# Keys written straight into the scores' operand, key and value projection in three products, another static order

**Profile.** How to read it: one execution, slowest core, us unless ns; L and a number is a source line. 1 busy time by engine, 2 the same in 40 slices (tenths; PEclk the granted TensorE clock), 3 DMA queues, 4 the chain that set the end, 5 groups by cost and what they waited for, 6 DMA issues and landing times.

```text
span 356.0 us, 6208 instructions; the slowest of 8 cores (350.4 to 356.0 us)
## 1 busy us (share of the span) xinstructions
PE 327.5 (92%) x2112; PEld 222.8 (63%) x2112; DVE 264.7 (74%) x791; ACT 185.7 (52%) x475; POOL 82.0 (23%) x114
## 2 busy tenths in 40 slices
PE   0499999799999999999999999999999999999992
PEld 0388846573554575766835545476468888888881
DVE  0649699787999995999899949479337875764184
ACT  1645211268793995876697987675356232221000
POOL 0000006211020330440182553474030022220000
PEclk9999965956999999999999999999999999999997
DMA  7997499405416143656565391203083333200032
GB/s 177 299 359 228 114 189 179 167 15 76 125 70 94 59 69 58 196 92 138 204 91 210 119 150 34 93 3 126 25 308 91 133 120 106 71 3 0 0 120 118
DMA packets 16840, 42.95 MB, mean 121 GB/s; under 512 B 3988, under 2 KB 4372, under 8 KB 16808
## 3 DMA queue, kind: packets, MB, share of 16 engines
q1 hardware_dynamic: 16472, 42.14, 43.5%
q0 software_dynamic: 336, 0.41, 0.8%
HBM read 29.32 MB, written 6.35 MB: 100 GB/s over the span
## 4 chain that ended last, share of the span: by engine, by line
PE 75%; DMA 10%; ACT 5%; DVE 5%; issue 2%; SPq 1%; POOL 1%; DVEq 0%; ACTq 0%
PE ps L841 12%; PE ps L785 12%; PE ps L754 12%; PE ps L700 10%; PE ps L731 9%; PE ps L767 7%; PE ps L770 7%; DMA w_raw<-wq 5%; ACT probs L880 3%; PE ps L687 2%; PE ps L818 2%; DMA qs<-xo 2%; DMA qs<-c_qrows 1%; DMA wst<-wf 1%; PE ps L830 1%
## 5 line engine op out<-in xcount | busy, mean ns | idle before, releaser
L1033 DVE CUSTOM_DVE_ANT_0 unused<-ps,distance 128x256 bf16<-128x256 f32 (+2 forms) x192 | 103.1, 598 | 16.4 <-PE ps L731 15.9
L880 ACT ACTIVATE probs<-ps 128x512 f32<-128x512 f32 (+7 forms) x256 | 90.5, 420 | 40.2 <-PE ps L754 37.3
L731 PE MATMUL ps<-ks,qs 96*128 96x256 f32 (+2 forms) x192 | 76.2, 424 | 5.0 <-DVE mxf L1033 2.1
L754 PE MATMUL ps<-qs,ks 116*128 116x512 f32 (+4 forms) x176 | 70.9, 420 | 2.4 <-ACT probs L880 1.8
L700 PE MATMUL ps<-xw,wqs 128*128 128x512 f32 x192 | 51.6, 410 | 13.6 <-DVE xw L1008 13.6
L731 PEld LDWEIGHTS ps<-ks,qs 96*128 96x128 f32 x192 | 38.9, 206 | 23.3 <-DVE mx L1033 11.7
L754 PEld LDWEIGHTS ps<-qs,ks 116*128 116x128 f32 x176 | 34.2, 197 | 27.2 <-ACT probs L880 21.6
L700 PEld LDWEIGHTS ps<-xw,wqs 128*128 128x128 f32 x192 | 37.7, 200 | 20.9 <-DVE xw L1008 13.6
L1260 POOL TENSOR_SCALAR_AFFINE_SELECT probs<-probs 128x256 f32<-128x256 f32 x64 | 29.4, 474 | 77.8 <-ACT probs L880 77.6
L767 PE MATMUL ps<-probs,v 128*32 128x64 f32 (+7 forms) x512 | 43.9, 416 | 0.0
L770 PE MATMUL ps<-probs,ones 128*32 128x64 f32 (+7 forms) x512 | 42.2, 406 | 0.0
(11 more groups left out here) (123 smaller groups left out, 419.3 us busy)
## 6 DMA issues: line engine op xcount, KB each, us to landing
wst<-wf SPq DMA_DIRECT2D x13, 512.0 KB, 5.7
qs<-xo SPq DMA_DIRECT2D x18, 256.0 KB, 5.6
w_raw<-wq SPq DMA_DIRECT2D x8, 512.0 KB, 8.5
wf_d<-wst SPq DMA_DIRECT2D x8, 512.0 KB, 3.7
w_raw<-wo SPq DMA_DIRECT2D x8, 512.0 KB, 4.1
w_raw<-wf_d SPq DMA_DIRECT2D x8, 512.0 KB, 3.8
probs<-x_own SPq DMA_DIRECT2D x4, 512.0 KB, 8.2
probs<-x_other SPq DMA_DIRECT2D x4, 512.0 KB, 11.2
```

The costliest lines, as they stand in the source:

```text
L731: nc.tensor.matmul(mx_ps[use_of(g, m) % MXB][:, 0:keys], qs[0:3 * D, g % 2, h, q * P:(q + 1) * P], ks[0:3 * D, k0:k0 + keys], start=True, ...
L754: nc.tensor.matmul(o, ks[0:KR, n * P:(n + 1) * P], qs[0:KR, t % 2, h:h + heads, STEP * n:TQ], start=True, stop=True).then_inc(sc_done, 1)
L880: nc.scalar.activation(prob(n)[:, h, :], sc_ps[(t * SC + i) % SCB][:, at_col:at_col + N], ACT.Exp, scale=SLOPE[t * HPG + h]).then_inc(exp_ ...
L1033: nc.vector.tensor_tensor_reduce(out=unused[:, m % 2, 0:keys], in0=mx_ps[use % MXB][:, 0:keys], in1=distance[:, d0:d0 + keys], scale=1.0, ...
```

**Starting point.**

- time, median of 3 runs: 360.54 us (359.83 to 360.82)
- the profiled execution: 357.73 us, span 356.0 us on its slowest core, core 2
- mean granted clock, core 2: 0.956
- TensorE matmuls busy: 327.5 us, 92% of the span
- VectorE busy: 264.7 us, 74%
- ScalarE busy: 185.7 us, 52%
- TensorE busy from 0 to 20 us: 6.35 us
- TensorE busy from 100 to 140 us: 39.62 us, clock 1.00
- TensorE busy from 300 to 340 us: 40.00 us, clock 1.00

**Computes.**

```python
def attention(hidden_states, Wqkv, Wo):             # 4 x 1024 x 1024, 32 heads of 32, one key and value head
    qkv = hidden_states @ Wqkv
    q = qkv[..., :nH * d].reshape(B, S, nH, d)
    k = qkv[..., nH * d:nH * d + d]
    v = qkv[..., nH * d + d:]
    scores = jnp.einsum('bqhd,bkd->bhqk', q, k) * scale
    scores = jnp.where(causal[None, None], scores + alibi[None], NEG_INF)
    probs = jax.nn.softmax(scores, axis=-1)
    attn = jnp.einsum('bhqk,bkd->bqhd', probs, v).reshape(B, S, H)
    return attn @ Wo
...
x = _layernorm(x + attention(x, Wqkv, Wo))
x = _layernorm(x + jnp.einsum('bsd,od->bso', x, quantize_dequantize(weight)) + bias)   # groups of 128, 4 bits
```

**Modification.** The key and value weights stay side by side, but each matmul now takes 64 columns: high by high, high by low and low by high, three for each tile of 128 contracted rows, accumulated in one place; low by low is left out. So the two parts need no addition. ScalarE casts the keys' high half from the PSUM bank straight into rows 0 to 31 of `ks` and copies it to rows 64 to 95, VectorE subtracts it from the bank into rows 32 to 63 and copies the values. The staging tiles and the transfers `put_keys` are gone. All numbers in `TIMES` are new. Read as lists: the loads were in the order own tokens 0 and 1, query weights 0, own 2 and 3, other 0, query weights 1, ..., key and value weights; they are now query weights 0, key and value weights, own 0 and 1, identity, own 2, ... . On TensorE the fourth projection is now interleaved with the pieces of the first group, where it stood whole ahead of them. The load of query weights 4 stood behind `load_w` 3 and 4 and the transfers of the keys; it now stands between `load_w` 3 and 4.

```diff
     "SP": {
-        "load_wkv": {None: (2.030506, 0.064831)},
+        "load_wkv": {None: (-24.290521, 0.559196)},
...
-        "load_own": {0: (-36.338543, 5.342868), 1: (-30.706059, 8), 2: (-10.838386, 0.970528), 3: (-9.176673, 4.403723)},
-        "load_other": {0: (-8.807556, 0.050439), 1: (5.999138, 0.702044), 2: (7.328877, 8), 3: (11.985163, 0.120466)},
-        "put_keys": {0: (22.15237, 0.036396), 1: (30.521591, 2.502515), 2: (44.276598, 0.336373)},
+        "load_own": {0: (-22.786032, 0.02121), 1: (-20.532733, 0.260955), 2: (-6.387405, 3.840932), 3: (-5.12326, 1.235327)},
+        "load_other": {0: (-4.154005, 0.190744), 1: (-3.458401, 0.42869), 2: (2.679843, 0.257431), 3: (11.971003, 0.736514)},
         "load_wq": {
-            0: (-15.048754, 0.443676), 1: (-6.692574, 0.23251), 2: (5.798383, 0.054045), 3: (15.078117, 0.25575),
-            4: (60.140091, 5.515653), 5: (78.818976, 0.801319), 6: (95.223984, 5.710185), 7: (101.441238, 0.038795),
+            0: (-24.341837, 0.214037), 1: (-2.568794, 0.321913), 2: (7.272257, 0.328293), 3: (17.249925, 0.029865),
+            4: (21.857635, 0.037539), 5: (32.371437, 0.192743), 6: (55.81367, 0.299426), 7: (61.549728, 0.051168),
...
     "PE": {
-        "project_kv": {0: (-22.421974, 3.617821), 1: (4.44801, 7.606243)},
+        "project_kv": {0: (-17.921045, 0.520833), 1: (-8.373041, 0.194096)},
         "project": {
-            0: (-32.557576, 0.043851), 1: (-16.75716, 0.615728), 2: (7.030702, 1.403732), 3: (11.659785, 0.492028),
+            0: (-25.578116, 0.104761), 1: (-12.426301, 0.078854), 2: (-1.525462, 0.172898), 3: (2.483369, 0.650505),
...
         "piece": {
-            0: (18.568028, 1.403169), 1: (37.769391, 1.207359), 2: (45.877115, 1.16543), 3: (69.39939, 0.71507),
+            0: (2.497953, 0.752034), 1: (15.085892, 1.222156), 2: (25.303312, 0.815859), 3: (34.332894, 0.719678),
...
@@ -470,8 +468,7 @@
         stage_wkv = probs[:, 2 * KT * CH:2 * KT * CH + KT * 2 * D].rearrange("p (k c) -> p k c", c=2 * D)
 
         flat = at[:, :, :].rearrange("p g q -> p (g q)")
-        kv, vt = flat[0:2 * D, 0:S], flat[0:D, S:2 * S]
-        k_hi, k_lo = (flat[0:D, (2 + n) * S:(3 + n) * S].bitcast(f32r) for n in range(2))
+        vt = flat[0:D, 0:S]
 
         wo_hi, wo_lo = xo, xw
         wf_hi = [wf_hi_0, xo[:, 0, :, :]]
@@ -497,8 +494,8 @@
         x_hi, x_lo = sem("x_hi"), sem("x_lo")
         wq_in, wq_hi, wq_lo = [sem(f"wq_in{n}") for n in range(2)], sem("wq_hi"), sem("wq_lo")
         ones_set = sem("ones_set")
-        kv_done, kv_part, k_sum, k_hi_done, k_lo_done, k_in = (sem(n) for n in ("kv_done", "kv_part", "k_sum", "k_hi_done", "k_lo_done", "k_in"))
-        v_sum, v_turned, v_set = sem("v_sum"), sem("v_turned"), sem("v_set")
+        kv_done, k_hi_done, k_lo_done = sem("kv_done"), sem("k_hi_done"), sem("k_lo_done")
+        v_out, v_turned, v_set = sem("v_out"), sem("v_turned"), sem("v_set")
         q_done, q_hi, q_lo, q_in = sem("q_done"), sem("q_hi"), sem("q_lo"), [sem(f"q_in{n}") for n in range(2)]
         mx_done, mx_taken, mx_joined, mx_turned, mxt_done, mxt_steps = (sem(n) for n in ("mx_done", "mx_taken", "mx_joined", "mx_turned", "mxt_done", "mxt_steps"))
         neg_in = [sem(f"neg_in{n}") for n in range(2)]
@@ -627,14 +624,8 @@
             def load_distance():
                 sp.dma_start(distance[:, :], distance_h).then_inc(distance_in, 16)
 
-            def put_keys(n):
-                row, half, done = ((0, k_hi, k_hi_done), (2 * D, k_hi, k_hi_done), (D, k_lo, k_lo_done))[n]
-                sp.wait_ge(done, HV)
-                sp.dma_start(raw(ks[row:row + D, :]), raw(half)).then_inc(k_in, 16)
-
             items = [(-4, load_wkv), (-2.9, load_qscale), (-2.75, load_ident), (-2.7, load_distance)]
             items += [(-3.9 + 0.1 * c, load_own, c) for c in range(XC)] + [(-3.4 + 0.1 * c, load_other, c) for c in range(XC)]
-            items += [(-2.2 + 0.02 * n, put_keys, n) for n in range(3)]
             items += [(-3.5, load_wq, 0), (-2.95, load_wq, 1), (-2.1, put_queries, 0)]
             items += [(t_project(g, KT) + 0.12, put_queries, g) for g in range(1, NG)]
             items += [(t_turn(g) + 0.05, put_maxima, g) for g in range(NG)]
@@ -683,8 +674,9 @@
                     pe.wait_ge(wkv_lo, 1)
                 if k % KX == 0:
                     pe.wait_ge(x_lo, half * XC + k // KX + 1)
-                for n in range(2):
-                    last = nc.tensor.matmul(kv_ps[half][:, :], wkvs[:, k, :], src[:, n, k, :], start=(k == 0 and n == 0), stop=(k == KT - 1 and n == 1))
+                for n, (a, b) in enumerate(((0, 0), (0, 1), (1, 0))):
+                    last = nc.tensor.matmul(kv_ps[half][0:2 * D, :], wkvs[:, k, a * 2 * D:(a + 1) * 2 * D], src[:, b, k, :],
+                                            start=(k == 0 and n == 0), stop=(k == KT - 1 and n == 2))
                 if k == KT - 1:
                     last.then_inc(kv_done, 1)
 
@@ -703,7 +695,7 @@
 
             def turn_values():
                 pe.wait_ge(ident_in, 16)
-                pe.wait_ge(v_sum, 2)
+                pe.wait_ge(v_out, 2)
                 for n in range(KB):
                     last = nc.tensor.transpose(vt_ps[:, n * D:(n + 1) * D], vt[:, n * P:(n + 1) * P], ident[0:D, 0:D])
                 last.then_inc(v_turned, 1)
@@ -726,7 +718,8 @@
                 if m == 0:
                     pe.wait_ge(q_in[g % 2], 16 * 3 * (g // 2 + 1))
                     if g == 0:
-                        pe.wait_ge(k_in, 48)
+                        pe.wait_ge(k_hi_done, 2 * HV)
+                        pe.wait_ge(k_lo_done, HV)
                 bank_free(g, m)
                 nc.tensor.matmul(mx_ps[use_of(g, m) % MXB][:, 0:keys], qs[0:3 * D, g % 2, h, q * P:(q + 1) * P], ks[0:3 * D, k0:k0 + keys],
                                  start=True, stop=True).then_inc(mx_done, 1)
@@ -912,13 +907,13 @@
 
             mine = lambda a, half: a.rearrange("c (j s) -> c j s", s=SPLIT)[:, :, 1 - half]
 
-            def kv_low_part(half):
-                act.wait_ge(kv_done, half + 1)
-                nc.scalar.copy(mine(kv, half), kv_ps[half][2 * D:4 * D, :]).then_inc(kv_part, 1)
-
-            def keys_high(half):
-                act.wait_ge(k_sum, half + 1)
-                nc.scalar.copy(mine(k_hi, half), mine(kv[0:D, :], half)).then_inc(k_hi_done, 1)
+            def keys_high(half, row):
+                if row == 0:
+                    act.wait_ge(kv_done, half + 1)
+                    nc.scalar.copy(mine(ks[0:D, :], half), kv_ps[half][0:D, :]).then_inc(k_hi_done, 1)
+                else:
+                    act.wait_ge(k_hi_done, 2 * half + 1)
+                    nc.scalar.copy(mine(ks[2 * D:3 * D, :], half), raw(mine(ks[0:D, :], half))).then_inc(k_hi_done, 1)
 
             def wkv_high():
                 act.wait_ge(wkv_in, 16)
@@ -974,7 +969,7 @@
 
             items = [(-3.8, wkv_high), (-3.2, wq_high, 0), (-2.8, wq_high, 1), (-2.6, q_high, 0)]
             items += [(-3.7 + 0.5 * half + 0.1 * c, x_high, half, c) for half in range(HV) for c in range(XC)]
-            items += [(-2.9 + 0.8 * half, kv_low_part, half) for half in range(HV)] + [(-2.7 + 0.8 * half, keys_high, half) for half in range(HV)]
+            items += [(-2.7 + 0.8 * half + 0.03 * row, keys_high, half, row) for half in range(HV) for row in range(2)]
             items += [(t_project(g, KT) + 0.03, q_high, g) for g in range(1, NG)]
             items += [(t_wq(g), wq_high, g) for g in range(2, NG)]
             items += [(t_score(t, i) + 0.03, exps, t, i) for t in range(NG) for i in range(SC)]
@@ -1119,17 +1114,13 @@
 
             mine = lambda a, half: a.rearrange("c (j s) -> c j s", s=SPLIT)[:, :, 1 - half]
 
-            def keys_sum(half):
-                dve.wait_ge(kv_part, half + 1)
-                nc.vector.tensor_tensor(mine(kv[0:D, :], half), kv_ps[half][0:D, :], mine(kv[0:D, :], half), ALU.add).then_inc(k_sum, 1)
-
             def keys_low(half):
-                dve.wait_ge(k_hi_done, half + 1)
-                nc.vector.tensor_tensor(mine(k_lo, half), mine(kv[0:D, :], half), raw(mine(k_hi, half)), ALU.subtract).then_inc(k_lo_done, 1)
-
-            def values_sum(half):
-                dve.wait_ge(kv_part, half + 1)
-                nc.vector.tensor_tensor(mine(vt, half), kv_ps[half][D:2 * D, :], mine(kv[D:2 * D, :], half), ALU.add).then_inc(v_sum, 1)
+                dve.wait_ge(k_hi_done, 2 * half + 1)
+                nc.vector.tensor_tensor(mine(ks[D:2 * D, :], half), kv_ps[half][0:D, :], raw(mine(ks[0:D, :], half)), ALU.subtract).then_inc(k_lo_done, 1)
+
+            def take_values_of(half):
+                dve.wait_ge(kv_done, half + 1)
+                nc.vector.tensor_copy(mine(vt, half), kv_ps[half][D:2 * D, :]).then_inc(v_out, 1)
 
             def wkv_low():
                 dve.wait_ge(wkv_hi, 1)
@@ -1142,8 +1133,8 @@
 
```

(43 more changed lines are left out.)

180 lines of the change are left out of this document (80 added, 100 removed), and 15 rows, old and new, of the table TIMES.

**Forecast.** TensorE was taken to set the end, with gains only in the first 100 us: 360.5 - 3 (start) + 3.6 (third product) - 6.5 (pieces, clock, earlier fifth query weights) = 354.6 us, range 347 to 362 us.

**Outcome.** The kernel now needs 1.7% less time.

The kernel after takes 354.26 us (353.85 to 355.4, 4 runs), the kernel before 360.68 us in the same comparison (359.83 to 361.24, 4 runs): ratio 0.983, 95% interval 0.9802 to 0.9858. The profiled execution of after took 354.4 us, its span is 352.7 us on the slowest core, core 6; that of before (357.73 us) was shorter than its median, so the two traces show only half of the difference.

A forecast was written before the change was run, and what follows sets the result against it.

The forecast's parts named there:

- the start: At the first projection: query, key and value weights issued first let the first product start sooner, about 3 us gained.
- The prediction's first step: Whole kernel: TensorE is busy almost without a break from 100 us on, so gains lie in the first 100 us.
- The third product: Keys and values on TensorE: 24 matmuls a half take 5.45 us instead of 3.63, costing 3.63 us for both.
- The pieces: First group's pieces, interleaved with the fourth projection, can start about 5 us earlier; counted within 6 to 7 us together.
- The clock and the earlier constant rows: 50 to 55 and 75 to 80 us: fuller work restores part of the clock; fifth query weights, ahead of constant rows, asked earlier.
- The way to the other side: VectorE, full from 50 to 55 us, paces the pieces; tokens no sooner; only the third product's cost remains: 364 us; slower 0.17.

The follow-up runs named there:

- the old list of loads: The kernel after with SyncE's list of all transfers in the order of before, without the keys' transfers, other engines keeping the new order: 382.9 us, ratio 1.0592.

**Why the prediction held, and where its steps did not.**

The kernel went from 360.7 to 354.3 us; 354.6 us had been forecast. That the total came so close is luck, as two misses cancel: the start brought 2.5 us less than forecast, and the clock and the earlier rows about as much more. The prediction's first step held, that the gain lies in the first 100 us: what follows the first product with the values takes 272 to 275 us on every core of both kernels.

**The main cause.** The new order, with keys that reach the scores' operand quickly, fills the stretch from 44 to 80 us without a long pause of TensorE. Two parts of the order are each necessary. With the fourth projection put whole ahead of the first pieces again, the new kernel took 364.1 us, 0.75% more than the kernel before beside it, where the new kernel takes 1.7% less. With the projection left between the pieces and only ScalarE's cast of the fifth query weights put back behind that of the fourth queries, it took 364.5 us, 1.4% more. Either gives back the whole gain, so the two losses do not add up. (In the first of these two runs TensorE's clock also stood at 0.81 for 15 us ahead of the pieces, which by an estimate from the clock cost up to 2.8 us; of its quicker cores, 0 to 3, the slowest took 358.1 us, where it takes 351.7 us in the new kernel.) The quick keys are part of it as well: keys and values computed the old way under the new order took 364.5 us, 0.8% more than the kernel before, and TensorE waited 3.3 to 6.7 us for the keys on every core. The projection alone, put between the pieces of the old kernel, made it slower: 362.3 us, 0.6% more.

Up to the first turn of the maxima the projection's place counts. From there to the first product with the values it counts that the constant rows, the maxima and the next weight tiles are sent early: that stretch took 21.3 to 26.0 us on the cores of the old kernel and 20.5 to 21.0 us on all cores of the new one. On the slowest core of the old kernel VectorE waited 2.6 us there for a weight tile, and then TensorE's granted clock stood at 0.56 from 70 to 85 us. The two other cores with such a wait were the next slowest, though their clock stayed at 1.00. No core of the new kernel waits so, and all have a clock of 1.00 there.

**The start, forecast 3 us earlier: missed.** The first query weights did land sooner (their cast began at 5.4 and not at 10.1 us), but they took the place of tokens. On the slowest cores of the two traces the cast of the last own tokens ended at 17.1 and not at 14.9 us, and the first projection ended at 21.1 us, before at 21.0 us; the mean over the cores is 20.4 us, before 20.9 us. So the start brought 0.5 us. I had seen that the last tokens set its end and counted 3 us all the same.

**The third product, forecast to cost 3.6 us: right.** A half takes 5.52 us and took 3.63 us, 3.8 us for both. The new key and value blocks in the old order took 364.8 us, 1.0% or about 4 us more than the kernel before, so the additions and transfers that went away give nothing back by themselves, as was said.

**The pieces, forecast to start 5 us earlier by going under the fourth projection: right as a term, not as a start.** They start at 42.0 to 44.2 us on the eight cores and started at 42.9 to 45.4 us, 1.4 us earlier in the mean, although the third product's 3.8 us now stand ahead of them. With 0.5 us from the start the move thus gave 4.7 us, close to the seven of eight parts of a projection of 5.45 us that now come behind the first piece. It hides the third product rather than bringing the pieces forward.

**The clock and the earlier constant rows, forecast together at 1 to 2 us: too small.** This is the rest of the 6 to 7 us that had been counted with the pieces. On the slowest cores of the two traces the stretch from the first turn to the first product with the values went from 26.0 to 21.0 us, 5.0 us. Start, third product, move and this stretch add up to -0.5 + 3.8 - 4.7 - 5.0 = -6.4 us. That is the measured gain, closer than terms deserve of which some are means and some of slowest cores; the two traces themselves differ by 3.3 us only. Of the causes named, fuller work while VectorE sets the pace was right for the clock from 50 to 60 us, and the constant rows were asked for earlier, as forecast, which lets the maxima go out earlier. The fall of the clock from 75 to 80 us had a cause that was not named: a pause of TensorE behind VectorE's wait for a weight tile. I had not looked for what stood behind the maxima in SyncE's list.

A pause and the clock behind it can be seen in the new kernel with the cast put back: on core 3 TensorE worked 1.78 us of the 5 us from 55 to 60 us, and the granted clock was 0.50, 1.2 GHz, from 60 to 65 us. The Trainium skill, page "TensorE: Matmul & The Clock Gate", section "What's actually happening", describes two states of TensorE's clock, 1.2 and 2.4 GHz, and puts the lower one behind idle time. This trace agrees, though in four runs here the clock also stood at 0.81 for a while, between the two. Idle time as the profile counts it does not show the other fall: the old kernel's clock stood at 0.50 from 50 to 55 us while TensorE counted as busy for 4.92 of 5 us.

**The way to the other side (364 us, VectorE's pace as before): it did not come**, though its premises were true. VectorE is full from 50 to 55 us in both kernels, a 512-key piece takes it 688 ns in both, and the tokens arrive no sooner. What it left out is that TensorE has other work to do in that time. With that work taken away again, by the projection put ahead of the pieces, the new kernel did take 364.1 us, the clock of 0.81 included.

**Open.** Four moves (the projection between the pieces, the cast, two weight maxima earlier on VectorE, an earlier load of the fifth query weights) bring the new key and value blocks in the old order from 1.010 to 0.995 of the kernel before; the rest to 0.983, some 4 to 5 us, belongs to the rest of the order. The traces point at VectorE's list behind the first turn; that was only argued. What the projection's place costs by itself and what by the clock that falls after it was not separated either. The old keys' slow way under the new order is in large part the transfer: the keys stood in the operand 10.8 us after their product, and 6.5 us of that passed between the issue of the last transfer and its landing; the direct way takes 1.4 us in all.

**What to carry to other kernels.**

Work that is added on the engine which sets the end can be paid back by moving other work of that engine under a stretch in which another one paces it: here the third product's 3.8 us were made up by a projection laid between the pieces. Read from the trace whether the start of the stretch and the clock say so. A block that is moved in one engine's list can come late for all lists that name its result, so look at what stands behind its consumers and move that with it; one cast left in its old place cost about 11 us here. With eight cores look at every core: in the traces the mean over the cores went from 352.8 to 351.2 us, the slowest from 356.0 to 352.7 us, and the slowest one had lost its time behind a wait that five others did not have.

**What was not expected of the hardware.**

A pause can cost more than its length. In the new kernel with the cast put back TensorE was busy 1.78 of the 5 us from 55 to 60 us on core 3, and the clock stood at 0.50 from 60 to 65 us; it was busy 2.92 us from 70 to 75 us, and the clock stood at 0.62 and 0.50 in the next two windows, although TensorE counted there as busy for 4.98 and 5.00 us. Cores of that run with a second fall took 360.4 to 362.5 us, those with none or a short one 352.8 to 354.7 us. Not every pause does it: behind pauses of 1.1 and 0.6 us two cores of the old kernel kept a clock of 1.00.

The clock also stood at 0.81, between its two levels of 0.50 and 1.00. In four runs (new blocks in the old order, old blocks in the new order, the projection ahead, the old list of loads) it did so on all eight cores ahead of the first pieces, for 15.1 us on cores 0 to 3, and within 8 us TensorE started 32 matmuls in place of 37. Why it came in these runs and in no trace of the two kernels is not known.

Half as many weight columns made the load shorter (134 ns, with 128 columns 188 ns) and the stream of matmuls no quicker: 24 took 5.52 us and 16 took 3.63 us, 230 and 227 ns each.

VectorE stood idle for a tile while products of the pieces, which come behind it in its list, were ready. The Trainium skill, page "TensorE: Matmul & The Clock Gate", section "Architectural detail: the array is 16× 32×32, not 1× 128×128", calls the queues of ScalarE and VectorE strictly first in, first out; the 2.6 us on core 2 of the kernel before agree.
